# A two-layer conditioned block rearranged: gelu kept in PSUM, normalising on ScalarE, the gated bias added early

**Trace summary.** How to read it: one execution, slowest core, us unless ns; L and a number is a source line. 1 busy time by engine, 2 the same in 40 slices (tenths; PEclk the granted TensorE clock), 3 DMA queues, 4 the chain that set the end, 5 groups by cost and what they waited for, 6 DMA issues and landing times.

```text
span 100.1 us, 1805 instructions
## 1 busy us (share of the span) xinstructions
PE 91.7 (92%) x584; PEld 78.6 (78%) x584; DVE 80.3 (80%) x182; ACT 58.9 (59%) x127; POOL 65.4 (65%) x54
## 2 busy tenths in 40 slices
PE   5989969999999969997999789999999999999960
PEld 4767834998698939885987479898998989899960
DVE  0486895999994999899489999799929891819991
ACT  5456289948689583994798006954089473564000
POOL 5065714455996799494995919458199999793800
PEclk9999999999999999999999999999999999999999
DMA  2999999085000920000000000000202000232053
GB/s 29 373 298 358 404 404 340 20 261 158 0 0 13 339 74 7 0 0 0 0 0 0 0 7 0 0 0 0 105 0 105 0 0 6 106 107 109 0 199 115
DMA packets 6792, 9.85 MB, mean 98 GB/s; under 512 B 872, under 2 KB 3704, under 8 KB 6784
## 3 DMA queue, kind: packets, MB, share of 16 engines
q1 hardware_dynamic: 6608, 9.73, 28.3%
q10 hardware_dynamic: 144, 0.01, 0.1%
q0 software_dynamic: 32, 0.02, 0.1%
HBM read 7.64 MB, written 2.11 MB: 97 GB/s over the span
## 4 chain that ended last, share of the span: by engine, by line
PE 33%; DVE 33%; POOL 16%; issue 6%; DMA 5%; SPq 3%; ACT 2%; DVEq 0%
DVE xhat L413 9%; POOL branch L584 7%; DVE norm_lo L425 6%; POOL xres L589 6%; PE ps_down L692 6%; PE ps_down L694 6%; PE ps_down L693 6%; DVE stats L382 6%; DMA xres<-in_x_dram 5%; PE ps_up L670 5%; PE ps_up L669 5%; PE ps_up L679 5%; DVE branch L444 3%; POOL rstd L578 3%; DVE mean_rstd L401 2%
## 5 line engine op out<-in xcount | busy, mean ns | idle before, releaser
L318 ACT ACTIVATE h<-ps_up,up_bias 128x256 f32<-128x256 f32 x48 | 19.7, 485 | 17.7 <-DVE h_lo L436 14.3
L584 POOL TENSOR_TENSOR branch<-branch,gate 128x512 f32<-128x512 f32 x14 | 22.7, 1619 | 10.0 <-DVE branch L444 9.9
L692 PE MATMUL ps_down<-w_down_hi,h_hi 128*128 128x256 f32 x80 | 23.0, 288 | 1.3 <-DVE h_lo L436 1.3
L436 DVE TENSOR_TENSOR h_lo<-h,h_hi 128x512 fp32r<-128x512 f32 x22 | 21.6, 1008 | 2.2 <-ACT h_hi L328 2.2
L694 PE MATMUL ps_down<-w_down_hi,h_lo 128*128 128x256 f32 x80 | 22.6, 283 | 0.0
L693 PE MATMUL ps_down<-w_down_lo,h_hi 128*128 128x256 f32 x80 | 22.6, 283 | 0.0
L589 POOL TENSOR_TENSOR xres<-xres,branch 128x512 f32<-128x512 f32 (+1 forms) x14 | 19.5, 1396 | 2.0 <-POOL branch L584 1.2
L669 PE MATMUL ps_up<-norm_hi,w_up_lo 128*128 128x512 f32 (+1 forms) x48 | 19.7, 411 | 0.2
L670 PE MATMUL ps_up<-norm_hi,w_up_hi 128*128 128x512 f32 (+1 forms) x48 | 18.9, 393 | 0.0
L328 ACT ACTIVATE h_hi<-h 128x512 fp32r<-128x512 f32 x24 | 14.3, 632 | 6.4 <-PE ps_down L694 5.8
L382 DVE BATCH_NORM_STATS2 stats<-xres 128x6 f32<-128x256 f32 x32 | 11.7, 411 | 7.8 <-POOL xres L589 4.2
(11 more groups left out here) (65 smaller groups left out, 119.4 us busy)
## 6 DMA issues: line engine op xcount, KB each, us to landing
xres<-in_x_dram SPq DMA_DIRECT2D x8, 256.0 KB, 5.5
gate<-gate_scratch SPq DMA_DIRECT2D x4, 512.0 KB, 4.5
ada_sb<-in_ada_w_dram SPq DMA_DIRECT2D x6, 256.0 KB, 5.8
out_dram<-xres SPq DMA_DIRECT2D x6, 256.0 KB, 2.1
w_up<-in_ff_w_dram SPq DMA_DIRECT2D x1, 512.0 KB, 7.1
w_down<-in_ff_w_dram SPq DMA_DIRECT2D x1, 512.0 KB, 7.6
out_dram<-xres SPq DMA_DIRECT2D x4, 128.0 KB, 1.7
w_up<-in_w_dram SPq DMA_DIRECT2D x1, 256.0 KB, 4.0
```

Of the source, the lines that this page charges most:

```text
L318: act.activation(h[:, m, cols], ps_up[m][:, cols], func, bias=up_bias[layer][:, m, bass.ds(b, 1)]).then_inc(gelu_done[m], 1)
L436: dve.tensor_tensor(h_lo[:, m:m + 2, cols], h[:, m:m + 2, cols], h_hi[:, m:m + 2, cols].bitcast(F32), ALU.subtract).then_inc(h_lo_ready[m ...
L584: pool.tensor_tensor(branch[:, hb, :, :], branch[:, hb, :, :], gate[:, bass.ds(HALVES * i + hb, 1), :].to_broadcast([P, CT, D]), ALU.mult) ...
L692: pe.matmul(dst, h_hi[:, m, rows], w_down_hi[layer][:, m, :], start=(m == 0), stop=False)
```

**Timings so far.**

| what | value |
|---|---|
| time, median of three runs | 102.05 us (101.93 to 106.21) |
| span of the profiled execution | 100.1 us |
| busy: TensorE, VectorE, ScalarE, GpSimd | 91.7, 80.3, 58.9, 65.4 us |
| TensorE busy in the stretch 50 to 60 us, and in 60 to 70, 70 to 80, 80 to 90 us | 8.78, and 10.00 in each |
| VectorE busy in the same four stretches | 9.44, 9.44, 7.71, 5.52 us |
| shares of the chain that ended last: PE, DVE, POOL | 33%, 33%, 16% |

**Task.**

```python
emb = jnp.dot(jax.nn.silu(t), ada_w) + ada_b
shift_msa, scale_msa, gate_msa, shift_mlp, scale_mlp, gate_mlp = jnp.split(emb, 6, axis=-1)
norm = _ln(x) * (1.0 + scale_msa[:, None]) + shift_msa[:, None]
h = jax.nn.gelu(jnp.dot(norm, ssm_w1) + ssm_b1, approximate=False)
ssm_out = jnp.dot(h, ssm_w2) + ssm_b2
x = x + gate_msa[:, None] * ssm_out
norm2 = _ln(x) * (1.0 + scale_mlp[:, None]) + shift_mlp[:, None]
hf = jax.nn.gelu(jnp.dot(norm2, ff_w1) + ff_b1, approximate=True)
ff_out = jnp.dot(hf, ff_w2) + ff_b2
x = x + gate_mlp[:, None] * ff_out
```

**Modification.** The programs of all engines are written anew; the products stay the same three.

- gelu writes back into the PSUM bank it reads (the SBUF tile h is gone); the high and low parts are made from that bank, one chunk of 512 at a time, and a bank is free again when the low part is done. h_hi, h_lo, branch and xhat have two slots each.
- ScalarE makes every xhat but the first; it needs mean * rstd with its sign turned, which GpSimd now computes beside the power.
- VectorE multiplies the down products by the gate straight from PSUM. The down bias times the gate is made in 8 rows, stored to DRAM and broadcast with the gates (twice the bytes), and GpSimd adds it to the residual once xhat has been made. GpSimd's sum with the residual stays.
- The low part of the wide up weights moves from VectorE to GpSimd; the order of loads, the transposes (by halves) and the order of up, transposes and down in the narrow steps change; loops are unrolled.

```diff
-                act.activation(h[:, m, cols], ps_up[m][:, cols], func,
+                act.activation(ps_up[u][:, half(hb)], ps_up[u][:, half(hb)], func,
...
-                dve.tensor_tensor(branch[:, hb, :, :], ps_down[hb][:, :, :],
-                                  down_bias[layer][:, :].rearrange("p (a f) -> p a f", a=1).to_broadcast([P, CT, D]),
-                                  ALU.add).then_inc(biased, 1)
+                dve.tensor_tensor(branch[:, i % BSLOTS, hb, :, :], ps_down[hb][:, :, :],
+                                  gate[:, b:b + 1, :].to_broadcast([P, CT, D]), ALU.mult).then_inc(gated, 1)
...
-                pool.tensor_tensor(branch[:, hb, :, :], branch[:, hb, :, :],
-                                   gate[:, bass.ds(HALVES * i + hb, 1), :].to_broadcast([P, CT, D]),
-                                   ALU.mult).then_inc(gated, 1)
+            def add_bias(i):
+                pool.wait_ge(gated_biases_loaded[layer_of(i)], 16)
+                pool.wait_ge(xhat_ready, TILES * (i + 1))
+                for hb in range(HALVES):
+                    b, dst = HALVES * i + hb, xres[:, group_of(i), pair(hb), :]
+                    pool.tensor_tensor(dst, dst, gated_bias[:, b:b + 1, :].to_broadcast([P, CT, D]), ALU.add
+                                       ).then_inc(bias_added, 1)
...
+            def add_residual(i, hb):
+                pool.wait_ge(bias_added, halves(i, hb))
+                pool.wait_ge(gated, halves(i, hb))
+                dst = xres[:, group_of(i), pair(hb), :]
+                pool.tensor_tensor(dst, dst, branch[:, i % BSLOTS, hb, :, :], ALU.add).then_inc(residual_done, 1)
...
+            split_weight(w_up_lo[1], w_up[1], w_up_hi[1], w_up_hi_ready[1], w_up_lo_ready[1])
+            add_bias(0)
+            add_residual(0, 0)
+            add_residual(0, 1)
+            ln_factors(4)
+            add_bias(1)
+            add_residual(1, 0)
+            add_residual(1, 1)
+            ln_factors(5)
+            add_bias(2)
+            add_residual(2, 0)
+            add_residual(2, 1)
+            add_bias(3)
             split_weight(w_down_lo[1], w_down[1], w_down_hi[1], w_down_hi_ready[1], w_down_lo_ready[1])
+            ln_factors(6)
+            add_residual(3, 0)
+            add_residual(3, 1)
+            ln_factors(7)
...
+                gelu(i, 0)
+                split_h(i, 0)
+                gelu(i, 1)
+                if i < LAST:
+                    split_norm(i + 1, 0)
+                    split_norm(i + 1, 1)
+                split_h(i, 1)
+                if i + 2 <= LAST:
+                    normalise(i + 2)
+                gelu(i, 2)
+                split_h(i, 2)
+                gelu(i, 3)
+                split_h(i, 3)
...
+            transpose_xhat(4, 0)
+            transpose_xhat(4, 1)
+            down(2, 0)
+            down(2, 1)
...
+            for i in range(NG, LAST + 1):
+                up(i, 0)
+                up(i, 1)
+                if i < LAST:
+                    transpose_xhat(i + 1, 0)
+                    transpose_xhat(i + 1, 1)
...
+                down(i - 1, 0)
+                up(i, 2)
+                up(i, 3)
+                down(i - 1, 1)
```

More of the change, by code:

```diff
@@ new lines, in store_half @@
+            def store_half(i, hb):
+                b = HALVES * group_of(i) + hb
+                sp.wait_ge(residual_done, halves(i, hb))
+                sp.dma_start(out[b].rearrange("(p c) f -> p (c f)", c=CT),
+                             xres[:, group_of(i), pair(hb), :].rearrange("p c f -> p (c f)")
+                             ).then_inc(out_stored, 16)
+            load_x(0)
+            load_x(1)
+            load_ada(0, SCALE)
+            load_ada(0, SHIFT)
+            load_w(w_up[0], w1, w_up_loaded[0])
@@ L254, in _ @@
+            load_x(2)
+            load_x(3)
+            load_w(w_down[0], w2, w_down_loaded[0])
+            load_ada(0, GATE)
+            load_ada(1, SCALE)
+            load_ada(1, SHIFT)
+            load_ada(1, GATE)
+            load_x(4)
+            load_x(5)
+            load_w(w_up[1], ff_w1, w_up_loaded[1])
+            load_x(6)
+            load_x(7)
+            share_gates(0)
+            load_w(w_down[1], ff_w2, w_down_loaded[1])
+            share_gates(1)
             for i in range(NG, LAST):
@@ L255, in _ @@
                 for hb in range(HALVES):
[L256 to L260, removed]
+                    store_half(i, hb)
             for t in range(TILES):
@@ L271, in _, with split_weight, normalise, split_norm @@
         def _(act):
+            def split_weight(dst, src, loaded, ready):
+                act.wait_ge(loaded, 16)
+                act.activation(dst[:, :, :], src[:, :, :], ACT.Identity).then_inc(ready, 1)
+            def normalise(i):
+                g, slot = group_of(i), i % XSLOTS
+                act.wait_ge(offset_done, i)
+                if i >= XSLOTS:
+                    act.wait_ge(transposed, halves(i - XSLOTS, 1))
+                for t in range(TILES):
+                    act.activation(xhat[:, slot, t, :], xres[:, g, t, :], ACT.Identity,
+                                   bias=mean_rstd[:, i, t:t + 1], scale=rstd[:, i, t:t + 1]
+                                   ).then_inc(xhat_ready, 1)
+            def split_norm(i, hb):
+                act.wait_ge(transposed, halves(i, hb))
+                for k in range(KD):
+                    b = HALVES * i + hb
+                    act.activation(norm_hi[:, group_of(i), k, half(hb)], ps_tr[hb][:, k, :], ACT.Identity,
+                                   scale=scale[:, k, b:b + 1]).then_inc(norm_hi_ready, 1)
+            def gelu(i, m):
+                func, u = (ACT.Gelu, ACT.Gelu_apprx_tanh)[layer_of(i)], bank(i, m)
+                act.wait_ge(up_done[u], halves(run(i), 1))
+                for hb in range(HALVES):
+                    b = HALVES * group_of(i) + hb
+                    act.activation(ps_up[u][:, half(hb)], ps_up[u][:, half(hb)], func,
+                                   bias=up_bias[layer_of(i)][:, m, b:b + 1]).then_inc(gelu_done[u], 1)
+            def split_h(i, m):
+                u = bank(i, m)
+                if i >= HSLOTS:
+                    act.wait_ge(down_done, halves(i - HSLOTS, 1))
+                act.wait_ge(gelu_done[u], halves(run(i), 1))
+                act.activation(h_hi[:, i % HSLOTS, m, :], ps_up[u][:, :], ACT.Identity).then_inc(h_hi_ready[u], 1)
             act.dma_start(cond_sb[:, :, :], cond).then_inc(cond_loaded, 16)
+            act.dma_start(bias_cols[:, :], biases).then_inc(biases_loaded, 16)
             act.wait_ge(constants_ready, 1)
@@ L278, in _ @@
             act.activation(table_probe[:, 1:2], minus_half[:, 0:1], ACT.Gelu)
[L280 to L306, removed]
@@ L338, in wide_step @@
-            def wide_step(i, last=False):
-                first = isinstance(i, int) and i == NG
-                gelu(1, i, [0, 1], False)
-                if not last:
-                    split_norm(i + 1, True)
-                split_h(1, i, 0, 0)
-                gelu(1, i, [2, 3], first)
-                split_h(1, i, 0, 2)
-                split_h(1, i, 1, 0)
-                split_h(1, i, 1, 2)
             split_weight(w_up_hi[0], w_up[0], w_up_loaded[0], w_up_hi_ready[0])
             act.wait_ge(scale_ready, 1)
-            split_norm(0, False)
+            split_norm(0, 0)
@@ L385, in ln_variance, with ln_sums @@
-            def ln_variance(layer, i, tiles=range(TILES)):
-                for t in tiles:
+            def ln_sums(i, hb):
+                g = group_of(i)
+                if layer_of(i) == 0:
+                    dve.wait_ge(x_loaded[HALVES * i + hb], 16)
+                else:
+                    dve.wait_ge(residual_done, halves(g, hb))
+                for t in range(CT * hb, CT * (hb + 1)):
+                    dve.bn_stats(stats[:, i, t, :], xres[:, g, t, :]).then_inc(stats_done, 1)
+                for t in range(CT * hb, CT * (hb + 1)):
@@ new lines, in split_norm, with split_h @@
+            def split_norm(i, hb):
+                dve.wait_ge(norm_hi_ready, KD * halves(i, hb))
+                b = HALVES * i + hb
+                for k in range(KD):
+                    dve.scalar_tensor_tensor(
+                        norm_lo[:, group_of(i), k, half(hb)], ps_tr[hb][:, k, :], scale[:, k, b:b + 1],
+                        norm_hi[:, group_of(i), k, half(hb)].bitcast(F32),
+                        ALU.mult, ALU.subtract).then_inc(norm_lo_ready, 1)
+            def split_h(i, m):
+                u, slot = bank(i, m), i % HSLOTS
+                dve.wait_ge(h_hi_ready[u], run(i) + 1)
+                dve.tensor_tensor(h_lo[:, slot, m, :], ps_up[u][:, :], h_hi[:, slot, m, :].bitcast(F32),
+                                  ALU.subtract).then_inc(h_lo_ready[u], 1)
@@ L548, in _ @@
-            wide_step(4, 0)
-            wide_step(5, 1)
-            wide_step(6, 1, ln=False)
-            wide_step(7, 1, ln=False, last=True)
```

(169 more changed lines are left out.)

488 lines of the change are left out of this document (178 added, 310 removed).

**Predicted.** The prediction took the VectorE and GpSimd chain before about 60 us as the bound. Of 4.8 us that TensorE waited, about 3 would come back: 102.05 less 3 is 99.0 us, with 95 to 103 in 8 cases of 10.

**Effect.** Run time went up by 13.1%.

| kernel | median, us | lowest to highest, us | runs |
|---|---|---|---|
| before | 102.16 | 101.93 to 106.21 | 4 |
| after | 117.25 | 114.62 to 119.02 | 4 |

The ratio after to before is 1.1315, with a 95% interval of 1.118 to 1.1451. Ratios here leave out the runs that lie over 1.5% above the fastest of their kernel, so a ratio can differ from that of the medians. The profiled execution of after took 116.27 us with a span of 114.4 us.

A forecast was written before the change was run, and what follows sets the result against it.

The forecast's parts named there:

- What bounds the kernel: Before about 60 us, where TensorE's gaps end: the chain of waits over VectorE and GpSimd to xhat of step 6.
- The sum: Whole kernel: 102.05 us less about 3 us of TensorE's waits gives 99.0 us; the tail behind the last matmuls stays.
- about 3 come back: TensorE's weight loads: of 4.8 us waited for VectorE's xhat (3.0) and bias eviction (1.8), about 3 us are regained.
- The prices of the single operations: Four tiles of xhat: about 3.0 us on VectorE, 2.4 on ScalarE; a bias sum on GpSimd about 1.30 us.
- I expect that xhat to be ready 2 to 4 us earlier: xhat of step 6, with xhat off VectorE and GpSimd's gate multiplication off the dependent path: ready 2 to 4 us earlier.
- The other side: Chain to xhat of step 6: ScalarE's and GpSimd's order and late gates cost 2 to 3 us, about 104.5; slower by over 2%: 0.16.
- The third part of that counter-case: Gates with twice the bytes land late; no size of its own, part of the 2 to 3 us.

**Why the prediction was wrong.**

The forecast was 99.0 us; the kernel took 117.25. The main cause is the order of two engines' lists: with the same work, and only VectorE's sums and GpSimd's power for the next steps put earlier, it took 103.70 us, 1.3% more than the kernel before.

**What bounds the kernel: right, as a place.** It said that what moves the end lies ahead of about 60 us, on the path from the residual over VectorE and GpSimd to the normalised tile (xhat) of step 6. In the changed kernel this tile began at 68.1 us instead of 55.0, and the runs that gained time had it earlier. But the loss doesn't arise there: at xhat of step 4 it was already 10.1 us (45.64 instead of 35.53 us), at step 7 14.1. The sum also took the waits of TensorE's weight loads for xhat and for the bias eviction over the whole span (3.0 and 1.8 us) as if they all lay ahead of step 6; there the loads waited only 1.9 us (0.52, 1.20 and 0.18 us from 56 to 58 us), so "about 3 come back" was too much even with xhat early.

**The prices of the single operations: right.** It expected about 2.4 us for four tiles of xhat on ScalarE; they took 2.08 us. It expected 1.30 us for a bias sum on GpSimd; it took 1.29. VectorE's busy time fell from 80.3 to 59.1 us.

**The step that failed: "I expect that xhat to be ready 2 to 4 us earlier".** It was ready 12 us later (at 70.2 us against 58.3). The sum took the removed operations off the path and left the order of the lists out. An engine runs its own list in order. In the new lists ScalarE makes xhat of step i + 1 ahead of gelus of step i, VectorE has the sums for xhat of step i + 2 behind the low parts of those gelus' results, and the second half of these sums behind the split of the tile that comes from xhat of step i + 1. So the sums no longer follow the residual but wait their turn: for step 4, VectorE took the second half's sums 6.55 us after the residual was there, where the kernel before took them 0.03 us after it. And one xhat waits for the one before it, over three engines: from xhat of step 4 to those of steps 5, 6 and 7 it took 10.7, 11.8 and 12.9 us (before 8.1, 11.3 and 12.0), and VectorE waited 35.1 us in all for ScalarE's high parts ahead of the low parts. With only the second half of VectorE's sums moved up, and the work the same, the time fell from 117.25 to 109.63 us (from 1.1315 to 1.0613 times before); xhat of step 4 began at 41.65 us instead of 45.64, that of step 7 at 72.3 instead of 81.1.

**The other side, named but under-priced.** The prediction's strongest counter-case was that GpSimd does the bias of step 3 and the low down weights ahead of the power of step 6, and that ScalarE's xhat stands ahead of two gelus; it priced all of that at 2 to 3 us. Putting the power ahead of those two pieces, with VectorE's sums moved up too, brought 103.70 us and distances of 8.0, 8.0 and 10.8 us, so the place of GpSimd's power was worth about 4.9 us on top (1.0613 less 1.0131, of 102.1; the first of the two ratios is known to within 1.8% either way). The place mattered, the load didn't: with GpSimd's bias sums left out altogether (20 us of its work) and the lists as changed, the kernel still took 114.29 us. The third part of that counter-case, that the gates with twice the bytes land late, shows too: the residual of step 0 was ready at 36.15 us instead of 31.87, behind a wait of GpSimd of 3.4 us for the broadcast of the gated bias.

**The clock, not in the prediction at all.** In the profiled execution the granted clock was half (1.2 GHz) from 19 to 25 and from 32 to 38 us, and the up products of steps 1 and 2 there took 5.46 and 5.50 us instead of 2.75. Both stand in the chain that leads to xhat of step 4, so by this chain the clock can hold up to about 5.5 of the 10.1 us (an estimate: the two durations less 2.75 each). From there to xhat of step 7 the chain has no row of TensorE. What the clock alone cost isn't separated: with products of zeros in TensorE's gaps the clock was full from 20 to 40 us and xhat of step 4 came no earlier (46.31 us), but that execution was at half clock before, from about 8 to 20 us. With both lists reordered and TensorE's two early gaps closed as well, runs at mean clocks of 0.983, 0.947 and 0.950 took 103.20, 103.50 and 104.41 us, so there a clock of about 0.95 goes with 0.3 to 1.2 us more.

**What stays open.** After the two moves 1.3% (0.8 to 1.8) are left. xhat of step 4 is then still 5.0 us late (40.53 instead of 35.53 us), behind the landing of the wide down weights and, almost as late, that of the gated bias. But the distances to step 7 are 8.0, 8.0 and 10.8 us instead of 8.1, 11.3 and 12.0, and xhat of step 7 begins at 67.31 us, only 0.4 us later than before. So in the better order the new arrangement does gain, 4.6 us between steps 4 and 7, and spends it on the late start; the rest of the difference of the spans (102.0 and 100.1 us) arises behind xhat of step 7, and no run shows from what.

The Trainium skill ("Perfetto Trace Analysis", section "Identifying the Most-Contended Engine") says to find the engine with the highest occupancy and to optimise that one first. By its weight loads TensorE was at 78% before and VectorE, by its busy time, at 80%; the change took VectorE to 52% and the time rose by 13%, and with the order put right VectorE was busy for only 58.6 us at 1.3% over the time before. So here a lighter busiest engine bought no time. The same page's section "Optimization Strategy" says to look at the gaps of the engine and at what releases them; that is what the waits above do, and it agrees.

**What to carry to other kernels.**

When work moves from one engine's list to another's, write down for each engine which item stands directly ahead of the moved one and what that item waits for, and follow this until it ends or comes back to the moved item of the step before: a closed turn sets a floor on the time of a step that no engine's busy time shows (10.7 us here from step 4 to step 5, and 8.0 with VectorE's sums moved up). Three engines with long waits for each other in a circle show where to look in the table of waits, but not how much there is to gain: the kernel with both lists reordered still has the same circle (25.7, 14.7 and 10.4 us instead of 35.1, 24.9 and 21.8). Compare the starts of the same tile before and after, step by step: the step at which it is first late is where the search begins. Put what the next step needs (sums, powers) ahead of what only this step needs, before a busy engine is made lighter.

**What the runs showed of the hardware that was not expected.**

VectorE's subtraction for the low part of h, which now reads one operand from PSUM, took 688 ns in the mean instead of 1008 for the same 128x512. In the kernel before its spread (min/median/max ns, then first and last start) was:

```profile
L436 DVE TENSOR_TENSOR h_lo<-h,h_hi x22: 674/688/1785, 27.0 to 92.4; 128x512 fp32r<-128x512 f32 x22
```

The median is the same 688 ns, so it's not the operation that was slow but some of its pieces. xhat on VectorE had a mean of 758 ns before and 409 after, and GpSimd's residual sum 1396 and 1286, so both engines ran nearer to their best in the changed kernel, where VectorE reads less from SBUF beside GpSimd. (The 409 ns are of four tiles at the start alone.) The Trainium skill ("GPSIMD Engine Reference", section "Specifications") states that GpSimd's interfaces to SBUF are shared with VectorE, with contention when VectorE's instruction has two inputs in SBUF or runs in a 2-port mode. The subtraction had two inputs in SBUF before and has one now, and its means agree. xhat reads a single tensor, and no run shows in which mode; and no run changed this alone, so the cause isn't shown.

The clock fell at different places in executions of nearly the same program: between 18 and 19 us in the profile of the changed kernel, where TensorE stood idle for 1.8 us, but between 8 and 9 us in that of the kernel with products of zeros put into TensorE's gaps, whose list is the same up to there and whose TensorE stood idle for 0.8 us shortly before.
